# Four convolution blocks over 64 samples: all samples through one block at a time, with x stored and reloaded between blocks

### What does this kernel compute?

```python
def _layer(x, style, w, b, mw, mb, typ):
    s = style @ mw.T + mb
    weight = SCALE * w * s[:, None, :, None]
    demod = lax.rsqrt(jnp.sum(weight * weight, axis=(2, 3)) + EPS)
    weight = weight * demod[:, :, None, None]
    if typ == 'same':
        out = vmap(_conv_same)(x, weight) + b[None, :, None]
    elif typ == 'upsample':
        out = vmap(_conv_up)(x, weight.transpose(0, 2, 1, 3)) + b[None, :, None]
        out = _blur(out, 2.0 * blur_k, (1, 1))
    elif typ == 'downsample':
        xb = _blur(x, blur_k, (2, 2))
        out = vmap(_conv_down)(xb, weight) + b[None, :, None]
...
# per block: x = x + layer3(layer2(layer1(layer0(x)))), with style cond_512
```

### Which lines change?

The order of the steps becomes: all 64 samples through block 0, then all through block 1, and so on. x no longer stays in SBUF between blocks: after each step it is stored to the output tensor, and loaded from there for the next block; a ring of 24 samples is kept. The ends are computed once per block for all 64 samples: GpSimd gathers the raw ends of each group as it finishes (block 0's come as an input of their own), `ends_ready` makes their inputs, and `edge_apply` writes the exact ends into x after it is reloaded. The split weights are kept for two blocks. The setup of block k + 1 lies in steps 16 to 26 of block k. At the start two bias stages of block 0 move from ahead of the first step to steps 8 and 10, and some low-part copies go to ScalarE and GpSimd.

```diff
-STEPS = [(2 * (p // (2 * NBLK)) + p % 2, (p // 2) % NBLK) for p in range(NG * NBLK)]
+STEPS = [(p % NG, p // NG) for p in range(NG * NBLK)]
...
-EDGE_SLOTS = (3, 4, 6, 7)
-PS = 2 * GS
+V_LATE, G_LATE = {2: 1}, {1: 0}
+NW = 2
+FIRST_EDGES, EDGE_SLOT, EDGE_STEPS = 48, 4, (0, 3, 4, 7)
+GATHER, APPLY = 1, 2
...
-SETUP_SLOTS = {0: (SQUARES, R_TAP0), 1: (STYLE,), 2: (DEMOD,), 3: (RECIP, R_TAP1), 4: (NEWTON,), 6: (R_TAP2,), 7: (TABLES,),
-               8: (SPLIT_W,), 9: (BIAS_U, SPLIT_R), 10: (BIAS_S,)}
+SETUP_SLOTS = {16: (SQUARES, R_TAP0), 17: (STYLE,), 18: (DEMOD,), 19: (RECIP, R_TAP1), 20: (NEWTON,), 22: (R_TAP2,),
+               23: (TABLES,), 24: (SPLIT_W,), 25: (BIAS_U, SPLIT_R), 26: (BIAS_S,)}
+FIRST_BIAS = {8: BIAS_U, 10: BIAS_S}
...
-        xe = sb("xe", [128, PS, 8])
-        ze = sb("ze", [128, PS, 8])
+        xr = sb("xr", [128, NB, 8])
+        xe = sb("xe", [128, NB, 8])
+        ze = sb("ze", [128, NB, 8])
...
+        def loads_at(n):
+
+            last = (NBLK - 1) * NB + NR * GS
+            for m in (n + 10, n + 13):
+                if m % GS == 0 and NR * GS <= m < NN and (m >= last) == (m == n + 10):
+                    return range(m, m + GS, 2)
+            return ()
...
+            def load(n):
+
+                p, use = pair_of(n)
+                st, k, b, sl = where(n)
                 if use > 1:
                     sp.wait_ge(s_out[p], 32 * (use - 1))
+                    if where(n - NR * GS)[1] < NBLK - 1:
+                        sp.wait_ge(s["xr"], st - NR + 1)
+                if k >= 1:
+                    q, made = pair_of(n - NB)
+                    sp.wait_ge(s_out[q], 32 * made)
+                src = out if k else x
+                sp.dma_start(X[:, sl:sl + 2, :], src[b:b + 2].rearrange("b p m -> p b m")).then_inc(s_in[p], 16)
+
+            def store(n):
+                p, use = pair_of(n)
+                st, k, b, sl = where(n)
+                if k < NBLK - 1:
+                    sp.wait_ge(s["xnew"], n + 1)
+                else:
+                    sp.wait_ge(s["oed"], b + 1)
+                sp.dma_start(out[b], X[:, sl, :]).then_inc(s_out[p], 16)
...
+                if 1 <= n <= (NBLK - 1) * NB:
+                    store(n - 1)
...
-                    o = ps[:, EP, 0:PS * 6].rearrange("p (s e c) -> p s e c", s=PS, e=2)
+                    o = ps[:, EP, 0:NB * 6].rearrange("p (s e c) -> p s e c", s=NB, e=2)
                     xv = xe[:, :, :].rearrange("p s (e c) -> p s e c", e=2)
                     for d in range(2):
                         m = pe.matmul(o, w0f[:, k, 2 * d:2 * d + 2, :], xv[:, :, :, d:d + 3], start=(d == 0), stop=(d == 1),
...
             conv0(0)
             g_products(0)
             conv0(1)
-            setup(0, BIAS_U)
             v_products(1)
-            setup(0, BIAS_S)
...
             w3first()
-            setup(0, SPLIT_W)
+            link(dve.tensor_tensor(tab["E1"][:, 0, :], sall[:, 2, :], sall[:, 1, :], ALU.mult))
             w3first_low()
+            recip(PARTS[1], 2)
             xlo(0)
...
+            def gather(st):
 
                 g, k = STEPS[st]
+                pool.wait_ge(s["xnew"], GS * (st + 1))
+                xv = X[:, st % NR * GS:(st % NR + 1) * GS, :]
+                sig(pool.tensor_copy(xr[:, g * GS:(g + 1) * GS, 0:4], xv[:, :, 0:4]))
+                sig(pool.tensor_copy(xr[:, g * GS:(g + 1) * GS, 4:8], xv[:, :, M - 3:M + 1]), "xr")
+                fence()
```

More of the change, by code:

```diff
@@ L83, in edge_tables, with build @@
     return np.concatenate([np.repeat(a.reshape(2, 8 * K), C, axis=0) for a in (y, o)], axis=1)
-def build(nc, x, pack, taps, w3in, small, sets, out):
+def build(nc, x, ends, pack, taps, w3in, small, sets, out):
     ctx = ExitStack()
@@ L101, in build @@
         beta = sb("beta", [128, NB])[:, :]
[L103 to L112, removed]
+        w0h = sb("w0h", [128, NW, 4, C], F32R)
+        w0l = sb("w0l", [128, NW, 4, C], F32R)
+        w2h = sb("w2h", [128, NW, 4, C], F32R)
+        w2l = sb("w2l", [128, NW, 4, C], F32R)
+        w2d = sb("w2d", [128, NW, 4, C], F32R)
+        rh = sb("rh", [128, NW, NJ, C], F32R)
+        rl = sb("rl", [128, NW, NJ, C], F32R)
+        w2dl = sb("w2dl", [128, NW, 4, C], F32R)
+        rd = sb("rd", [128, NW, NJ, C], F32R)
+        rdl = sb("rdl", [128, NW, NJ, C], F32R)
         names = ["S0", "T1", "bz", "bx", "E1", "E2", "D3", "ub", "sbb", "c3"]
@@ L134, in build @@
         gl = [sb(f"gl{i}", [128, QS // 2, 8, C], F32R) for i in range(3)]
-        xe = sb("xe", [128, PS, 8])
-        ze = sb("ze", [128, PS, 8])
[L138 to L143, removed]
+        xr = sb("xr", [128, NB, 8])
+        xe = sb("xe", [128, NB, 8])
+        ze = sb("ze", [128, NB, 8])
+        ye = sb("ye", [128, NB, 10])
+        se = sb("se", [128, NB, 8])
+        xo = sb("xo", [128, NB, 2])
+        uq = sb("uq", [128, NB])
+        oe = sb("oe", [128, NB, 2])
+        en = sb("en", [128, 2, NB, 2])
+        LC = NLAY * C
+        scr = sb("scr", [128, LC * (K + 6) + 2 * NJ * C + 8 * C])
         def xcols(lo, n):
-            return X[:, 2 * GS:3 * GS, :].rearrange("p s m -> p (s m)")[:, lo:lo + n]
-        LC = NLAY * C
+            return scr[:, lo:lo + n]
         wsq = xcols(0, LC * K)[0:C].rearrange("p (l t c) -> p l t c", l=NLAY, t=K)
@@ L202, in where, with pair_of @@
             g, k = STEPS[st]
[L203 to L220, removed]
+            return st, k, g * GS + i, n % (NR * GS)
+        def pair_of(n):
+            return n // 2 % NP, n // (NR * GS) + 1
         def applied(st):
-            return sum(1 for p in range(st + 1) if STEPS[p][1] < NBLK - 1)
+            return max(0, st - NG + 1)
         def v_at(n):
+            if n in V_LATE or n in V_LATE.values():
+                return (V_LATE[n] + V_LEAD) // QS if n in V_LATE else None
             q, i = divmod(n + V_LEAD, QS)
@@ L234, in edge_at @@
         def edge_at(n):
-            st, i = divmod(n, GS)
-            return (st // 2, EDGE_SLOTS.index(i)) if n >= 0 and st % 2 == 0 and i in EDGE_SLOTS else (None, None)
-        def finished_at(n):
[L241 to L250, removed]
-            return done
+            for k in range(NBLK):
+                i = n - k * NB - (EDGE_SLOT if k else FIRST_EDGES)
+                if i in EDGE_STEPS:
+                    return k, EDGE_STEPS.index(i)
@@ new lines, in edge_at, with ends_at @@
+            return None, None
+        def ends_at(n):
+            for k in range(NBLK):
+                if n == (k * NB + GATHER if k else FIRST_EDGES - 3):
+                    return k
+            return None
+        def finished_at(n):
+            first = (NBLK - 1) * NB
+            start = first + EDGE_SLOT + EDGE_STEPS[-1] + 1
+            done, at = [], first
+            for i in range(start, n + 1):
+                done = list(range(at, min(at + 4, i - 1, NN)))
+                at += len(done)
+            return done
@@ L253, in setup_at @@
+        def loads_at(n):
[4 more added lines that the diff above has]
+            return ()
         def setup_at(n):
-            k, i = n // PS + 1, n % PS
+            k, i = n // NB + 1, n % NB
             return (k, SETUP_SLOTS.get(i, ())) if k < NBLK else (None, ())
         def build_at(n):
-            at = [(0, step) for step in BUILD_FIRST.get(n, ())]
@@ L260, in build_at @@
-            return at + [(k, step) for k in range(1, NBLK) for step in BUILD.get(n - (k - 1) * PS, ())]
+            k, i = n // NB, n % NB
+            at = [(0, BUILD_FIRST[n])] if n in BUILD_FIRST else []
+            return at + ([(k + 1, BUILD[i])] if i in BUILD and k + 1 < NBLK else [])
         def sets_at(n):
-            return n // PS if n >= 0 and n % PS == (4 if n < PS else 2) and n // PS < NBLK else None
+            k, i = n // NB, n % NB
+            if n == max(BUILD_FIRST) + 1:
+                return 0
@@ L265, in build @@
+            return k + 1 if i == max(BUILD) + 1 and k + 1 < NBLK else None
         block = ctx.enter_context(nc.Block())
@@ L289, in _ @@
             sp.dma_start(pk[:, 0, OFF_W1N:OFF_W0], taps[0, :, OFF_W1N - PACK:OFF_W0 - PACK]).then_inc(s["wb"], 16)
-            for b in range(2, 2 * GS, 2):
-                load(b)
+            for n in range(2, 2 * GS, 2):
+                load(n)
             sp.dma_start(w3f[:, 1:, :, :].rearrange("p k j c -> p (k j c)"), w3in[:, 2 * C:]).then_inc(s["w3rest"], 16)
+            for n in range(2 * GS, NR * GS, 2):
+                load(n)
             for k in range(1, NBLK):
@@ L295, in _ @@
                 sp.dma_start(pk[:, k, PACK:WALL], taps[k]).then_inc(s_taps[k], 16)
-            for n in range(NN + 2):
+                if k == 1:
+                    sp.dma_start(xe[:, :, :], ends).then_inc(s["xend"], 16)
+            for n in range(NN + 4):
                 if n < NN and sets_at(n) is not None:
@@ L300, in _ @@
                     sp.dma_start(pk[:, k, ST:ST + NSET], sets[k]).then_inc(s_sets[k], 16)
+                if 1 <= n <= (NBLK - 1) * NB:
```

(214 more changed lines are left out.)

166 lines of the change are left out of this document (66 added, 100 removed).

### Where does the old version spend its time?

The page is one execution under the profiler, slowest core; times in us unless marked ns, Lnnn a source line. Parts: engine busy times, 40 slices in busy tenths (PEclk is TensorE's granted clock), DMA queues, the critical chain, the costliest instruction groups (busy, mean ns, idle before and its releaser), DMA issues.

```text
span 1414.6 us, 21233 instructions
## 1 busy us (share of the span) xinstructions
PE 1389.4 (98%) x7372; PEld 1176.6 (83%) x7372; DVE 1018.5 (72%) x1634; ACT 722.7 (51%) x1196; POOL 380.3 (27%) x778
## 2 busy tenths in 40 slices
PE   4999999999999999999999999999999999999998
PEld 3888888888888888888888888888888888888886
DVE  8897888877667667667677677677677676676674
ACT  5455454555645544545554545445555445455463
POOL 4525244252222131121321222131231311222121
PEclk9999999999999999999999999999999999999999
DMA  6000000001520000000340000000041000000004
GB/s 229 6 1 7 1 1 7 1 22 60 147 78 1 1 1 1 0 1 1 83 129 30 1 1 1 1 1 1 1 124 56 1 1 1 1 1 1 1 20 100
DMA packets 20633, 39.65 MB, mean 28 GB/s; under 512 B 1841, under 2 KB 3249, under 8 KB 20529
## 3 DMA queue, kind: packets, MB, share of 16 engines
q1 hardware_dynamic: 20096, 37.87, 9.4%
q10 hardware_dynamic: 432, 0.43, 0.1%
HBM read 21.48 MB, written 16.81 MB: 27 GB/s over the span
## 4 chain that ended last, share of the span: by engine, by line
PE 83%; DVE 1%; ACT 0%; issue 0%; POOL 0%; POOLq 0%; ACTq 0%
PE ps L361 25%; PE ps L363 25%; PE ps L362 25%; PE ps L367 3%; PE ps L368 3%; PE ps L460 1%; PE ps L479 1%; PE ps L470 1%; PE ps L450 0%; DVE X L670 0%; DVE X L783 0%; PE ps L317 0%; DVE xl L767 0%; POOL ze L1047 0%; DVE vl L799 0%
## 5 line engine op out<-in xcount | busy, mean ns | idle before, releaser
L577 ACT ACTIVATE zh<-ps,t_bx 128x512 fp32r<-128x512 f32 x256 | 176.1, 688 | 622.0 <-PE ps L363 617.1
L361 PE MATMUL ps<-zh,gh 128*128 128x512 f32 x1024 | 411.3, 402 | 0.2 <-DVE gl L819 0.2
L363 PE MATMUL ps<-zh,gl 128*128 128x512 f32 x1024 | 403.4, 394 | 0.0
L362 PE MATMUL ps<-zl,gh 128*128 128x512 f32 x1024 | 403.4, 394 | 0.0
L773 DVE SCALAR_TENSOR_TENSOR zl<-ps,t_bx,zh 128x512 fp32r<-128x512 f32 x256 | 190.8, 745 | 89.9 <-ACT zh L577 89.9
L363 PEld LDWEIGHTS ps<-zh,gl 128*128 128x128 f32 x1024 | 193.9, 189 | 45.9
L783 DVE SCALAR_TENSOR_TENSOR X<-ps,t_D,X 128x511 f32<-128x511 f32 x256 | 190.9, 746 | 52.4 <-PE ps L363 52.3
L362 PEld LDWEIGHTS ps<-zl,gh 128*128 128x128 f32 x1024 | 194.0, 189 | 41.2
L361 PEld LDWEIGHTS ps<-zh,gh 128*128 128x128 f32 x1024 | 193.1, 189 | 41.0 <-issue 0.3
L361 PE MATMUL ps<-xh,w0h 128*128 128x512 f32 x512 | 204.7, 400 | 0.8 <-DVE xl L767 0.8
L362 PE MATMUL ps<-xl,w0h 128*128 128x512 f32 x512 | 203.8, 398 | 0.0
(11 more groups left out here) (144 smaller groups left out, 2076.2 us busy)
## 6 DMA issues: line engine op xcount, KB each, us to landing
X<-x_in SPq DMA_DIRECT2D x32, 513.0 KB, 6.1
out_x<-X SPq DMA_DIRECT2D x64, 256.5 KB, 3.9
pk<-taps_in SPq DMA_DIRECT2D x3, 512.0 KB, 12.0
pk<-pack_in SPq DMA_DIRECT2D x3, 352.0 KB, 11.2
pk<-sets_in SPq DMA_DIRECT2D x4, 192.0 KB, 2.4
pk<-taps_in SPq DMA_DIRECT2D x2, 144.0 KB, 5.1
pk<-pack_in ACTq DMA_DIRECT2D x1, 224.0 KB, 3.4
w3f<-w_in SPq DMA_DIRECT2D x1, 192.0 KB, 10.9
```

Of the source, the lines that this page charges most:

```text
L361: pe.matmul(out_ap, ah, bh, start=first, stop=False, skip_group_check=True)
L362: pe.matmul(out_ap, ah, bl, start=False, stop=False, skip_group_check=True)
L363: return pe.matmul(out_ap, al, bh, start=False, stop=last, skip_group_check=True)
L577: act.activation(zh[n % 2][:, ZPAD:ZPAD + M], ps[:, ZP + n % 2, :], IDENT, bias=tab["bx"][:, k, b:b + 1]).then_inc(s["zhi"], 1)
```

### How long did it take before?

| what | before |
|---|---|
| median of three runs | 1417.65 us (1416.22 to 1419.01) |
| the profiled execution's own time, its span | 1416.44 us, 1414.6 us |
| TensorE busy | 1389.4 us (98%), 7372 matmul records |
| VectorE, ScalarE, GpSimd busy | 1018.5, 722.7, 380.3 us |
| TensorE busy in 0 to 40 us of the span | 22.0 us |
| granted TensorE clock, mean | 0.998 of full speed |
| DMA queue 1: moved, share of 16 engines | 37.87 MB, 9.4% |
| DMA, mean over the span | 28 GB/s |

### What happened to the run time?

New time over old: 0.983, so faster.

The kernel after takes 1393.28 us (median, 1393.11 to 1393.35), beside 1416.93 us for the kernel before in the same series: a ratio of 0.983, 95% interval 0.981 to 0.985. The profiled span is 1391.2 us against 1414.6 us, 23.4 us less.

A forecast was written before the change was run, and what follows sets the result against it. The prediction took TensorE to bound the kernel: 1417.7 us, less 18.5 for the exact ends, 4 for changes to the ends and back and 3 for the start, plus 1 for block borders, gave 1393 us, range 1383 to 1402.

The forecast's parts named there:

- TensorE bounds the kernel throughout: Whole kernel: from about 60 us on TensorE has next to no idle time, so its instruction stream plus the head sets the time.
- the stores and reloads lie off the path: Traffic of x between blocks: some 98 MB more, DMA's share from 9% to about a third, loads issued over 50 us ahead.
- The ends fall from 43.5 to 25 us: Exact ends on TensorE: 4 runs of 6.3 us instead of 16 of 2.72 us, 18.5 us saved.
- The last stage takes 0.115 us a record: Fourth stage of the exact ends, 128 columns a record: 8 x 0.115 us in each run of the ends.
- The handovers between kinds of matmul give 4 us: TensorE's changes to the ends and back: the next convolution's start costs 0.32 instead of 0.23 us; 48 fewer give 4 us.
- The two terms: The ends' float32 records, 18.5 us saved, and the changes to the ends and back, 4 us saved.
- The start gives 3 us: Head of the kernel: two subtractions fewer ahead of w3l, two bias stages and the end buffers' clearing gone, an estimated 3 us.
- block borders take 1 us back: Borders between blocks: new waits, as GpSimd works on four times as many columns, cost about 1 us.

### Why the prediction held, and where it missed

The main cause of the measured outcome is that the exact ends are computed in float32 matmuls four times as wide. A narrow float32 matmul record holds TensorE for 0.10 to 0.11 us whether it has 32 or 96 columns, and TensorE is the engine that sets the end: it is busy for 98% of the time in both kernels. Before, 416 such records in 16 runs of the ends took 43.5 us; after, 104 records took 27.7 us. With the handovers around them the ends give 18.0 us of the 23.4 us by which the profiled span fell; the other 5.4 us come from the start and the setups. With nothing but their width cut back to 16 samples the kernel took 1415.5 us, beside 1393.3 us after and 1417.0 us before. Four runs of the ends with such narrow records cost 46.9 us, the sixteen before 46.1 us, so it is the records and not the number of runs. In the profiled execution of that kernel, 24.1 us over the kernel after, 18.8 us are the records themselves, 4.4 us go with falls of the granted clock behind the ends of three blocks, which the kernel before didn't have there, and by 0.9 us it was late before its first ends.

Point by point:

- *TensorE bounds the kernel throughout, and the stores and reloads lie off the path.* Right. The moved bytes rose from 38 to 139 MB, DMA's share from 9.4% to 29.7%, and four steps without ends take 20.68 us before with DMA idle and 20.68 us after at 115 GB/s. TensorE shows no wait for X or for a load of it. The Trainium skill, SBUF — State Buffer, section SBUF: two separate sides, states that the engines' ports and the DMA ports can't contend; by that rule the traffic is free for TensorE, and the trace agrees.
- *The ends fall from 43.5 to 25 us, with a float32 record at 0.9 ns a column.* The rate was nearly right: 0.84 to 0.88 ns a column in the first three stages (1 us less than forecast in all), about twice the 0.45 ns of the split convolutions. The Trainium skill, FP8 and Floating Point Precision, TensorE Precision Notes, gives true float32 four passes through the array. With two records a matmul, each of them twice the time of a rounded one, the trace agrees.
- *The last stage takes 0.115 us a record.* This term was mis-sized: it took 0.23 us, 3.6 us more over 32 records. Its reads step over four elements, 16 bytes. With the input laid out so that the samples lie side by side it took 0.111 us and the kernel 1389.6 us. The Trainium skill, SBUF — State Buffer, section Door 1: The DMA port swizzle, in its note on 16-byte cachelines, asks for two reads in a line for full speed; by that rule the last stage, with one read a line, is the slow one, and both traces agree: the other stages, which read runs of two or three neighbours, keep to 0.84 to 0.88 ns a column. The rule's threshold wasn't tested between these cases. In the kernel before, the last stage had the same step, and its records of 32 columns took 0.10 us like those of the other stages: there it was hidden under the fixed cost.
- *The handovers between kinds of matmul give 4 us.* Mis-sized too. The forecast took 0.09 us a change, from the 0.32 instead of 0.23 us between two starts behind a stage; but most of that lies within the stage's own time, which was already counted, and the chain of waits gives that convolution 0.26 us. By the starts of X's update, one run of the ends costs 2.88 us where its records take 2.72, and 7.02 where they take 6.91; the saving is 16 x 0.16 - 4 x 0.11 = 2.1 us. The two terms together gave 18.0 us instead of the forecast 22.5.
- *The start gives 3 us, mainly from the wait for w3l, and block borders take 1 us back.* This step failed in its mechanism, and its size came out too low. The wait for w3l (the low part of the first weights for `v_products`) fell by 0.2 us: the two subtractions ahead of it on VectorE took 1.36 us, but without them VectorE made another table in 0.22 us, waited 0.63 us for ScalarE's part of w3h, and took 0.43 us longer over w3l itself. With the old order of the start put back the kernel took 1394.2 us, 0.9 us more, and 1.5 us more by step 16 of its profiled execution. No new waits came at the block borders. What the forecast left out are the setups of blocks 1 to 3. Before, each lay in the same steps as a run of the ends, and its instructions on VectorE delayed the ends' input: TensorE waited three times for it, 2.7 us together. In steps 16 to 48 two setups cost 4.1 and 4.0 us before; after, where they lie clear of the ends, one costs 3.2 us. That makes 1.7 us. With the 1.5 us of the order of the start, some 2.2 of the 5.4 us remain, in the first 16 steps, where the setup of block 1 lay beside the start and where the longest of the three waits, 1.6 us, was. How they divide isn't known: the old start as it was run left out the clearing of the ends' buffers and other work that the kernel before had there, and no run put setups and ends into the same steps again. That the overlap is the cause is read from the traces alone.

So the sum of 1393 us was met because two errors cancelled: the ends gave 4.5 us less than forecast, and the start and the setups 3.4 us more. That the two nearly cancelled was luck. The rest is that the kernel before took 1416.9 us in this series, 0.7 us less than the 1417.7 us from which the sum started, and rounding.

### What carries over to other kernels?

Where TensorE is full, look for small float32 matmuls with a flat price: if records of 32 and of 96 columns take the same 0.1 us, gathering their columns into fewer matmuls is nearly free until the columns outgrow that price: here 128 columns that lay side by side still took 0.11 us, and 256 took 0.23. When you widen such a matmul, check how its moving operand lies: a step that did not show at 32 columns doubled the price at 128. Before you credit a wait to the engine that the view names, look what that engine was itself waiting for: here GpSimd was idle and VectorE's queue held it up. And extra DMA traffic that is issued ten steps ahead can pay for a better order of the work: 101 MB more cost this kernel nothing that its steps show.

### What did the runs show of the hardware?

- A float32 matmul whose moving operand is read at a step of 16 bytes took 0.23 us a record for 128 columns, and 0.11 us when the same values lay side by side.
- Behind 32 back-to-back float32 records of 32 columns, 3.5 us in which no clock loss was seen, the granted clock went from 2.4 to 1.2 GHz for about 3.4 us in three of four blocks (0.55 of full speed over 337.0 to 340.5 us). The kernel after, with 8 records of 128 columns in the same place, kept 2.4 GHz from 26 us of its span to the last update. Why the third block was spared isn't known.
